# Attention pieces spaced further apart among feed-forward blocks, with a second pause before the first turned chunk

### Which function is being tuned?

```python
# x: (2, 2048, 512), ctx: (2, 77, 512), all float32
x = x + cross_attention(layernorm(x), ctx)      # 16 heads of 32, softmax over 77 context rows
h = layernorm(x)
q   = (h @ Wq).reshape(b, t, 2, 4, 64)          # product keys: two halves, 4 heads
sim = einsum('btphn,hkpn->pbthk', q, keys)      # 64 keys per half
sc, ix = top_k(sim, 8)                          # 8 per half -> 64 sums -> best 8 of 2048 experts
w = silu(h . down_embed[idx]) * softmax(scores)
experts = sum(w * up_embed[idx])                # 4 heads x 8 experts per token
mlp = (silu(h @ Wg + bg) * (h @ Wu + bu)) @ Wd + bd     # 512 -> 2048 -> 512
x = x + mlp + experts
```

### What was edited?

Two costs in the schedule's table rise, and one pause is added in the list of attention pieces. No instruction is added, removed or altered; the places of the pieces among the blocks' steps change, on all engines alike.

```diff
 COST = {"keys": 1.5, "vals": 2.0, "stats": 1.0, "root": 0.8, "centre": 0.8, "wq": 1.4, "flip": 1.9, "q": 1.6, "pause": 1.8,
-        "score": 1.0, "soft": 2.8, "turn": 0.9, "pv": 1.0, "wo": 0.8, "out": 1.9, "w2": 0.8, "sim": 0.8}
+        "score": 1.2, "soft": 2.8, "turn": 1.2, "pv": 1.0, "wo": 0.8, "out": 1.9, "w2": 0.8, "sim": 0.8}
...
-    out += [soft.pop(), ("pause", i), ("turn", i, 0)]
+    out += [soft.pop(), ("pause", i), ("pause", i), ("turn", i, 0)]
```

### What did one profiled run look like?

How to read it: one execution, slowest core, us unless ns; L and a number is a source line. 1 busy time by engine, 2 the same in 40 slices (tenths; PEclk the granted TensorE clock), 3 DMA queues, 4 the chain that set the end, 5 groups by cost and what they waited for, 6 DMA issues and landing times.

```text
span 2485.4 us, 30339 instructions
## 1 busy us (share of the span) xinstructions
PE 2315.7 (93%) x10216; PEld 1862.1 (75%) x10216; DVE 1737.4 (70%) x3819; ACT 1076.9 (43%) x1597; POOL 1225.1 (49%) x1105
## 2 busy tenths in 40 slices
PE   6588969998999999999999999999999999999999
PEld 5366758877787778877777777877788777877877
DVE  5479736887469775796659875696767966597434
ACT  2234424444354454455435453544544444353333
POOL 2027861377417771377414763177622775147720
PEclk9789989999999999999999999999999999999999
DMA  2543424553357543675347853598626973268843
GB/s 106 201 138 75 75 50 170 157 107 69 73 181 145 90 74 114 174 123 118 73 149 179 115 77 68 176 162 101 81 91 185 127 97 71 75 130 119 101 115 106
DMA packets 160504, 288.13 MB, mean 116 GB/s; under 512 B 49246, under 2 KB 49246, under 8 KB 156766
## 3 DMA queue, kind: packets, MB, share of 16 engines
q1 hardware_dynamic: 127582, 285.61, 52.8%
q0 software_dynamic: 32768, 0.59, 1.0%
HBM read 240.76 MB, written 45.00 MB: 115 GB/s over the span
## 4 chain that ended last, share of the span: by engine, by line
PE 47%; DVE 18%; POOL 18%; issue 10%; ACT 3%; SPq 2%; DMA 1%; ACTq 0%; DVEq 0%; POOLq 0%
POOL routing L1234 18%; PE bank L361 15%; PE bank L363 15%; PE bank L362 15%; PE bank L358 2%; SPq L392 2%; DVE first0L L966 1%; DVE first1L L966 1%; DVE den L818 1%; DVE gate L985 1%; DVE mx L807 1%; DVE seen L927 1%; DVE share L923 1%; DVE second1L L972 1%; DVE same L913 1%
## 5 line engine op out<-in xcount | busy, mean ns | idle before, releaser
L1234 POOL DMA_INDIRECT routing<-share,place x1024 | 1124.6, 1098 | 751.0 <-DVE place L932 390.4
L361 PE MATMUL bank<-zT,first0H 128*128 128x512 f32 x768 | 309.5, 403 | 27.4 <-DVE first0L L966 14.7
L361 PE MATMUL bank<-zT,first1H 128*128 128x512 f32 x768 | 309.5, 403 | 19.3 <-DVE gate L980 12.7
L363 PE MATMUL bank<-zT,first0L 128*128 128x512 f32 x768 | 304.8, 397 | 0.0
L362 PE MATMUL bank<-zT,first0H 128*128 128x512 f32 x768 | 304.8, 397 | 0.0
L363 PE MATMUL bank<-zT,first1L 128*128 128x512 f32 x768 | 304.8, 397 | 0.0
L362 PE MATMUL bank<-zT,first1H 128*128 128x512 f32 x768 | 304.6, 397 | 0.0
L1161 ACT ACTIVATE hid0H<-gate 128x512 fp32r<-128x512 f32 x128 | 80.9, 632 | 433.3 <-PE bank L363 222.7
L1226 POOL TENSOR_TENSOR xt<-xt,bd_row 128x512 f32<-128x512 f32 x32 | 50.2, 1574 | 401.2 <-DVE zn L752 389.1
L1161 ACT ACTIVATE hid1H<-gate 128x512 fp32r<-128x512 f32 x128 | 80.9, 632 | 352.7 <-PE bank L363 185.7
L361 PE MATMUL bank<-second0H,hid0H 128*128 128x512 f32 x512 | 203.1, 397 | 0.0
(11 more groups left out here) (158 smaller groups left out, 4854.4 us busy)
## 6 DMA issues: line engine op xcount, KB each, us to landing
stage<-in_mlp SPq DMA_DIRECT2D x128, 512.0 KB, 7.7
stage<-in_experts SPq DMA_DIRECT2D x256, 256.0 KB, 2.7
routing<-zero SPq DMA_DIRECT2D x64, 512.0 KB, 4.4
stage<-in_mlp SPq DMA_DIRECT2D x128, 256.0 KB
dense<-routing SPq DMA_DIRECT2D x128, 256.0 KB, 3.6
routing<-share,place POOLq DMA_INDIRECT x1024
xt<-in_x SPq DMA_DIRECT2D x32, 256.0 KB, 6.0
plane<-in_wqT SPq DMA_DIRECT2D x8, 1024.0 KB, 7.5
```

The lines of the kernel that those rows point to most:

```text
L361: pe.matmul(o, lH, rH, start=start, stop=False)
L363: return pe.matmul(o, lL, rH, start=False, stop=stop)
L1234: g_.indirect_dma_start(out=table[i], out_offset=bass.IndirectOffsetOnAxis(ap=place[i % 2][:, t, k:k + 1], axis=0), in_=share[i % 2][:, t, ...
```

### What were the times without the change?

| | us |
|---|---|
| median of 3 runs | 2487.07 (2485.87 to 2491.21) |
| the profiled execution, its own time | 2486.59 |
| its span in the profile | 2485.4 |
| TensorE (PE) busy | 2315.7 (93%) |
| VectorE (DVE) busy | 1737.4 (70%) |
| ScalarE (ACT) busy | 1076.9 (43%) |
| GpSimd (POOL) busy | 1225.1 (49%) |

### Faster or slower?

Run time went up by 1.3%.

The changed kernel takes 2518.57 us (median of 4 runs, 2514.4 to 2525.95) against 2486.47 us (2484.13 to 2491.21): 32 us slower, a ratio of 1.013, 95% interval 1.0099 to 1.0161.

The account below looks back on a forecast made before the run. The prediction took TensorE to set the time, busy 2315.7 of 2485.4 us. It summed 2487 - 20 (shorter attention waits) + 10.8 (late last tile) to about 2478, and said 2479 us, range 2468 to 2491 us.

Parts of the forecast that it names:

- no work is added: Whole schedule: the change adds no work and only moves pieces later, 8.0 units per tile, a unit being roughly 1.4 us.
- In the last tile eight units reach the end as some 10.8 us: Last tile: first scatter moves about 10.8 us later against the blocks, and with no slack nearly all reaches the end.
- In earlier tiles these arrivals stay hidden: Tiles before the last: the following tile's attention stretches the blocks, so late arrivals of the first expert's weights stay hidden.
- About 20 us less waiting in the attention: TensorE's attention waits: some 10 us less for softmax scaling and some 10 us less for scores and chunks.
- 39 us of waits that the forecast wanted to reach: TensorE from 180 us on: 13.3 us scaling, 12.9 us low halves, 10.3 us scores, about 2.5 us more for chunks.
- Of the 13.3 us for the softmax scaling some 10 go: TensorE's seven waits before the first turned chunk: the second pause gives scaling about 2 us more, removing some 10 us.
- the 3.58 us from which the forecast sized the second pause: TensorE's largest wait for the softmax scaling, 3.58 us, set against about 2 us more from the second pause.

### Why the change made the kernel slower, and why the prediction was wrong

The forecast was 2479 us, faster by 8; measured are 2518.6 us, slower by 32.

**The main cause.** The pieces of attention and routing form one list, which the schedule uses up by cost units, about one half-block step each. The change adds 8.0 units per tile ahead of the routing, whose scatters have to end before the tile's first expert block. Delaying the routing by 8.0 units with the attention untouched gave 2520.1 us: as slow as the change itself. The forecast failed at two steps: it took "no work is added" to mean that a later routing costs nothing by its place, where it costs 24 us, and it let late weights cost time in the last tile only, where tile 1 waits 8.0 us too. Late weights cost 22 us more than before, against the 10.8 us of the sum. The table takes the two effects apart; "always on time" means that tiles 1 to 7 load the routing weights of the tile before, so that none of these loads waits for scatters.

| | weights waited for | weights always on time |
|---|---|---|
| kernel before | 2486.8 us | 2481.4 us |
| routing 8.0 units later | 2520.1 us | 2505.4 us |
| the change (same place of the routing, attention spread) | 2518.6 us | 2491.4 us |

Down the right column: the delay costs 24 us by the place of the work among the blocks, and the spread attention saves 14. From right to left: waiting for late weights costs 5 us before and 27 us in the change. Net: 24 - 14 + 22 = 32. The 24 and the 14 carry an uncertainty of 1.5 us or more, as the 2505.4 us were measured on another chip, where the kernel before takes 2488.3 us.

The delay is also larger than 8.0 units in the middle of the program. The list of a tile can't begin before that of the tile before has ended, so lateness is handed on: by the schedule the routing of tiles 1 to 7 ends 7, 13, 18, 14, 13, 9 and 6 half-block steps later than before. The forecast reckoned with the 8.0 units of one tile.

**"In the last tile eight units reach the end as some 10.8 us": right.** The forecast had the last tile's scatters start later against the blocks and nearly all of it reach the end. VectorE's wait for the first expert's weights grew there by 10.2 us (8.8 to 19.0), TensorE's behind it by 10.1 us (3.46 to 13.59). The gap costs more than itself, because the clock falls in it. Windows of the changed kernel around this gap (columns: window, length, busy us and instructions of PE, PEld, DVE, ACT, POOL, granted clock, DMA share, GB/s):

```profile
2415.00:2421.00 6.00, 3.22 (x15) 2.33 (x13) 0.00 (x0) 0.00 (x0) 4.48 (x6) 1.00 0.02 0
2421.00:2427.00 6.00, 0.00 (x0) 0.00 (x0) 0.00 (x0) 0.00 (x0) 0.59 (x1) 0.60 0.21 17
2427.00:2433.00 6.00, 1.19 (x3) 1.02 (x4) 3.19 (x5) 2.25 (x5) 0.00 (x0) 0.50 0.91 340
2433.00:2439.00 6.00, 6.00 (x22) 4.78 (x21) 2.59 (x4) 2.17 (x4) 0.00 (x0) 0.76 0.67 214
2439.00:2445.00 6.00, 6.00 (x28) 4.95 (x28) 2.59 (x4) 2.31 (x5) 0.00 (x0) 1.00 0.44 139
```

In the idle stretch the granted clock goes to 0.50, which is 1.2 GHz, and the first 6 us of full work behind it run at a mean of 0.76: 22 matmuls instead of 28. A gate is a VectorE operation that stands once in each block, so its start marks the block. From the ninth to the 25th block's gate the last tile takes 122.4 us in the change and 106.6 us with weights on time: 15.8 us, of which 13.6 are the gap; the other 2.2 fit the slow clock. The Trainium skill, "TensorE: Matmul & The Clock Gate", section "What's actually happening", gives the gate just two states, half and full rate, set by how busy the array has been; these rows agree: they show 1.00 and 0.50, and values between only as means.

**"In earlier tiles these arrivals stay hidden": wrong.** In tile 1 VectorE waited 10.01 us for the weights and TensorE 8.01 us behind it. With weights on time the changed kernel's tile 1 is 11.7 us shorter from its ninth to its 25th gate (162.8 against 174.5). The forecast looked at the last tile, whose blocks are not stretched by the attention of a next one, but tile 1 starts with a backlog: by the schedule its routing ends 35 half-block steps into the tile (28 before), the latest of all.

**"No work is added", so a later routing costs only by its deadline: wrong, and the step that was missing.** The routing's pieces are VectorE work, and it matters beside which blocks they stand. By the schedule tile 3's routing ended in block 1 of the tile (the first is block 0), and ends in block 4 now. In tiles 1 to 7 together 131 of the routing's 479 units stood beside MLP blocks before, and 234 stand there now. While routing runs beside MLP blocks TensorE is idle for 18.8 us before and 35.2 us in the change, 0.14 and 0.15 us per unit; beside expert blocks for 8.4 and 4.2 us, 0.02 us per unit.

The same shows in TensorE's idle time between the gates of the first and the ninth block, added up over tiles 1 to 7: 25.5 us before, 41.6 us in the change, and 42.8 us with the routing delayed alone. This sum hardly depends on the weights: with them on time it is 44.0 us in the change. The delay by itself costs in the next eight blocks too, where the next tile's attention now starts later: with weights on time 41.0 us there against 31.8 us without the delay. The spread attention wins its share back in these blocks, 23.8 us.

The changed kernel's VectorE timeline in block 1 of tile 4:

```profile
1397.59 1.22 DVE L913 TENSOR_TENSOR same<-expert 128x1024 bf16<-128x1024 f32 x1
1398.85 1.23 DVE L917 TENSOR_TENSOR work<-same,row 128x1024 f32<-128x1024 bf16 x1
1399.99 0.74 DVE L980 SCALAR_TENSOR_TENSOR gate<-bank,bias_col,gate 128x512 f32<-128x512 f32 x1
...
1405.37 1.22 DVE L966 TENSOR_TENSOR first1L<-stage,first1H 128x1024 fp32r<-128x1024 f32 x1
```

And TensorE's row behind it:

```profile
1400.79 0.50 PE L361 MATMUL bank<-zT,first0H 128*128 128x512 f32 x1 [1.65 <-DVE gate L980]
```

Two routing operations (L913, L917) stand straight ahead of the MLP gate, and TensorE waits 1.65 us for the bank that the gate empties. The split of a block's first weights takes VectorE 1.22 us in an MLP block (at 1405.37 us) and 0.69 us in an expert block (at 2430.98 us), and the schedule grants 1.3 units per step there against 1.04. Which of these makes TensorE wait in MLP blocks was not tested. It is not VectorE's load as a whole: before the change it is busy for 69% of the time in MLP blocks and 83% in expert blocks (tiles 1 to 6).

When the grants, the units that each half-block step may use up, were raised by 6%, so that the routing ended about where it had ended before or earlier, with scores and chunks still spaced wider, the sum over the first eight blocks was 16.2 us and the kernel took 2481.6 us. That run shows that the spacing itself is not what costs. It is no clean proof of a gain by spacing, as part of its lower idle time stands in tile 0, where the first routing now ends three steps earlier.

**"About 20 us less waiting in the attention": the mechanism is real, the size was too large, and it was lost again.** With weights on time the spread saves 14 us at equal routing place (2491.4 against 2505.4). With weights waited for at most 1.5 us are left (2518.6 against 2520.1, within the spread of the runs), because blocks that get to the first expert sooner wait there instead: in the last tile the scatters end at the same time with and without the spread (2421.6 and 2421.4 us), and VectorE is there 2.9 us sooner and waits 3.3 us longer. In tile 1, VectorE's wait for weights is 10.0 us with the spread attention and none without it. There VectorE comes 6 us sooner (669.9 against 675.9 us), but the scatters also end 6 us later (673.7 against 667.4 us). Time saved ahead of a deadline held by another engine is given back at the deadline.

With weights waited for, of the 39 us of waits that the forecast wanted to reach (scaling, low halves and scores) 34.5 us are still there, so only 4.5 us of its 20 came.

**"Of the 13.3 us for the softmax scaling some 10 go": this holds for the pause alone.** The second pause by itself leaves 1.9 us of this wait and makes the kernel 7 us faster, 2479.8 us. In the full change 11.0 us stay. The scaling itself is longer there. VectorE's timeline in the changed kernel, tile 1:

```profile
621.38 3.08 DVE L824 TENSOR_TENSOR plain<-plain,rden 128x1232 f32<-128x1232 f32 x1
...
632.65 3.06 DVE L824 TENSOR_TENSOR last_probs<-last_probs,rden 128x1232 f32<-128x1232 f32 x1
```

GpSimd's timeline at the second of them:

```profile
632.15 0.96 POOL L1234 DMA_INDIRECT routing<-share,place  x1 [0.30 <-issue]
633.13 1.27 POOL L1226 TENSOR_TENSOR xt<-xt,bo_row 128x512 f32<-128x512 f32 x1
634.57 2.00 POOL L1234 DMA_INDIRECT routing<-share,place  x1 [0.17 <-issue]
```

The same operation takes 1.44 to 1.51 us in 24 of its 32 instances here. The other 8 take 2.5 to 3.3 us, and in each of them GpSimd's row addition (L1226) runs at the same time; before the change 2 of 32 do. Four of TensorE's five waits for the scaling (5.58, 1.32, 1.33 and 1.63 us) stand right behind a stretched one. An estimate from these rows, taking each stretch of 1.6 to 1.8 us off the wait behind it, is that some 6 of the 11.0 us come from it. Before the change the longest of these waits, the 3.58 us from which the forecast sized the second pause, stood behind a stretched scaling (3.06 us) as well. The row additions queue on GpSimd among the scatters, so a shifted schedule drops them in other places.

### What carries over to other kernels?

When pieces of a background list are spaced out, everything behind them moves, and where one tile's list has to end before the next begins, the delay adds up from tile to tile (here 8 units, 6 to 8 steps, became up to 18). Before doing it, find what the end of the list feeds (here a serial run of 128 scatters with a deadline at the first expert block) and what kind of block the tail will slide into, in the tightest tile, not in the typical one. Spread with the end held fixed: the same change with the grants raised by 6% was 37 us faster than without, some of it in tile 0, whose routing ended earlier too. Try the parts one at a time: the second pause here was worth 7 us by itself.

### What did the runs show of the hardware?

- A VectorE operation with two operands in SBUF (128x1232, 1.44 us) takes 3.06 us when a GpSimd addition of 128x512 (1.27 us) falls into it; where only scatters that GpSimd issues (0.96 us each) fall into it, it takes 1.44 to 1.51 us (20 instances in the changed kernel). The Trainium skill, "SBUF — State Buffer", section "SBUF: two separate sides", says that VectorE with two SBUF inputs and a GpSimd operation that reads SBUF exclude each other, and that the one that started first keeps the ports. The traces agree that they collide. But here VectorE's record starts first (632.65 against 633.13 us) and it is VectorE that is stretched, by 1.62 us, more than GpSimd's 1.27. In all 8 stretched instances the scaling ends 1.30 to 1.32 us after the addition ends, though it had started between 0.69 us before the addition and 0.13 us after it: it looks as if the time already spent were lost and the work were done once the addition is over. GpSimd's starts are rough in a profile, so which of the two really came first stays open.
- A GpSimd scatter costs 0.96 us of engine time at the median, but the 128 of the last tile take 184 to 187 us, 1.45 us each. GpSimd is busy with them for 138 to 140 us, as some take up to 2.7 us; 47 us are gaps that the profile puts down to issue, one of them 9.5 us long (8.6 before).
- After 13.6 us of idleness TensorE worked at a granted clock of 0.76 on average for the next 6 us. What a gap cost on top of itself did not grow with its length: with gaps of 3.46, 6.0, 8.4, 10.35 and 13.6 us in five of the kernels the stretch of the last tile from the ninth to the 25th gate grew by 5.3, 8.7, 10.9, 13.1 and 15.8 us against 106.6 us without a gap, so 1.9 to 2.7 us more than the gap.
